# Gathering rows by chunk from one joined table, turning x0 by DMA, and splitting W1 in three

### What does this kernel compute?

```python
# ids: (1024, 39); tbl_f: (1000 to 125000, 16); f0: (39*39, 128); f1, f2: (128*39, 128)
x0 = jnp.stack([tbl_0[ids[:, 0]], ..., tbl_38[ids[:, 38]]], axis=1)     # (1024, 39, 16)
xk, outs = x0, []
for W in (f0, f1, f2):
    z = jnp.einsum('bfd,bgd->bfgd', x0, xk).reshape(b, f * g, d)
    xk = jnp.einsum('bpd,pm->bmd', z, W)                                # (1024, 128, 16)
    outs.append(xk)
z = jnp.sum(jnp.concatenate(outs, axis=1), axis=-1)                     # (1024, 384)
h = jnp.concatenate([z, dense_ctx], axis=1)
h = jnp.maximum(h @ W_top1 + b_top1, 0.0)
h = jnp.maximum(h @ W_top2 + b_top2, 0.0)
y = h @ W_top3                                                          # (1024, 1)
```

### What does the change do?

- The 39 tables are joined to one on the host. A chunk has its own ten gathers of 128 rows, four fields of 32 samples in each; the last one has three fields. The row numbers of all chunks are loaded at once, and VectorE adds each table's first row to them (`rows_of`). Three chunks are gathered ahead of the loop, later ones during it; a ring of four `emb` buffers takes the place of `emb` and `staged`.
- A chunk is stored from `emb` by three DMAs, where it was two from `staged`.
- `x0t` no longer comes from TensorE. ScalarE copies the chunk in another order (`spread`), a DMA writes it to a second scratch (`xt_dram`), and another loads it in the layout of `x0t`, 40 columns with field `f` at `10 * (f % 4) + f // 4`; three `x0t` buffers take the place of two. The column for layer 2's own sum, which was `mask` written once to `diag`, is now the 40th column of `x0t`, set to ones.
- W1 is loaded, and its high and low parts are made, in three parts of 13 fields. The load of the first chunk's rows stands ahead of W2's.
- The stores and the warm-up of TensorE stand at other places (`STORE_AT` 16 for 10, `WARM_UP` 16 for 10).

```diff
+GATHERS = -(-FIELDS // 4)
+COLS = 4 * GATHERS
+AHEAD = 4
+W1_PARTS = 3
+WARM_UP = 16
...
-STORE_AT = 10
+STORE_AT = 16
+SPREAD_AT = 12
+SECOND_STORE_AT = 5
 MULT_AT = (6, 8, 10, 12, 14, 16, 18)
 L1_AT = (0, 2, 4, 6, 8, 10, 12)
-FIELDS_AT = 8
-X0T_AT = 9
...
+def column(f):
+
+    return GATHERS * (f % 4) + f // 4
...
-        ids = sb("ids", [P, FIELDS], I32)
-        emb = sb("emb", [P, FIELDS, DIM])
-        staged = sb("staged", [P, FIELDS, DIM])
+        ids = sb("ids", [P, ALL, GATHERS], I32)
+        first = sb("first", [P, GATHERS], I32)
+        rows_of = sb("rows_of", [P, ALL, GATHERS], I32)
+        emb = sb("emb", [P, AHEAD, GATHERS, DIM])
+        spread = sb("spread", [P, DIM, GATHERS])
 
         same = sb("same", [ROWS, 2, N])
         pairs = sb("pairs", [ROWS, PAIRS, N])
-        x0_fields = sb("x0_fields", [FIELDS, N])
-        x0t = sb("x0t", [P, 2, UNITS, FIELDS])
+        x0t = sb("x0t", [P, 3, 4, UNITS, GATHERS])
...
-                wait(sp, s_xn, n)
-                sp.dma_start(x0_fields[:, :], x0_dram[c, 0:FIELDS, :]).then_inc(s_fields, LAND)
-
-            sp.dma_start(ids[:, :], ids_t[0]).then_inc(s_ids, LAND)
+
+            def load_x0t(n):
+
+                sp.wait_ge(s_xt_dram, LAND * (n + 1))
+                if n >= 3:
+                    sp.wait_ge(s_acc, dve_ops(2 * n - 5, GROUPS - 1))
+                    sp.wait_ge(s_prod, act_banks(2 * n - 5, ON_ACT[-1]))
+                    sp.wait_ge(s_diag, n - 2)
+                sp.dma_start(x0t[:, n % 3, :, :, :].rearrange("p j s k -> p (j s) k"),
+                             xt_dram[n % 2].rearrange("j s n k -> n (j s) k")
+                             ).then_inc(s_x0t[n % 3], LAND)
+
+            sp.dma_start(ids[:, :, :], t_ids).then_inc(s_ids, LAND)
+            sp.dma_start(first[:, :], t_first).then_inc(s_ids, LAND)
             sp.dma_start(mask[:, :], t_mask).then_inc(s_masks, LAND)
             sp.dma_start(ident[:, :], t_ident).then_inc(s_masks, LAND)
             sp.dma_start(ws[:, :, :], t_wu).then_inc(s_w0, LAND)
             sp.dma_start(prod[0:ROWS, 0, 0, 0:PAIRS * P],
                          t_wl.rearrange("p i m -> p (i m)")).then_inc(s_w0, LAND)
-            sp.dma_start(gram[:, 0:FIELDS, :], t_w1).then_inc(s_w1, LAND)
+            for i in range(W1_PARTS):
+                sp.dma_start(gram[:, w1_part(i), :], t_w1[:, w1_part(i), :]).then_inc(s_w1[i], LAND)
+            load_rows(0)
+            load_x0t(0)
             sp.dma_start(w2[:, :, :], t_w2).then_inc(s_w2, LAND)
             for dst, src in ((top1[:, :, :], t_top1[0:3 * P, :].rearrange("(k p) n -> p k n", p=P)),
                              (top1c[:, :], t_top1[3 * P:3 * P + CTX, :]),
                              (top2[:, :, :], t_top2.rearrange("(k p) n -> p k n", p=P)),
                              (top3[:, :], t_top3), (b1[:, :], t_b1), (b2[:, :], t_b2)):
                 sp.dma_start(dst, src).then_inc(s_top, LAND)
-            for n in range(ALL):
+            for n in range(1, ALL):
                 load_rows(n)
+                load_x0t(n)
...
-            def gather(t, f):
+            def gather(n, k):
+                if n >= AHEAD and k == 0:
+                    pool.wait_ge(s_spread, n - AHEAD + 1)
+                    pool.wait_ge(*stored(n - AHEAD))
+                m = CHUNK_B * min(4, FIELDS - 4 * k)
                 pool.indirect_dma_start(
...
+                    emb[0:m, n % AHEAD, k, :], None, t_table,
+                    bass.IndirectOffsetOnAxis(ap=rows_of[0:m, n, k:k + 1].bitcast(U32), axis=0),
+                ).then_inc(s_emb[n % AHEAD], LAND)
+
+            def gathers_at(g, u):
+                if g == 0:
+                    gather(AHEAD - 1 + u // GATHERS, u % GATHERS)
+                elif g + AHEAD < ALL and u % 2 == 0:
+                    gather(g + AHEAD, u // 2)
...
-            gathers(0, range(FIELDS))
-            gathers(1, range(AT_ONCE))
+            pool.wait_ge(s_rows, 1)
+            for n in range(AHEAD - 1):
+                for k in range(GATHERS):
+                    gather(n, k)
             for g in range(ALL):
-                t, c = g // CHUNKS, g % CHUNKS
                 for u in range(SLOTS):
-                    gathers_at(t, SLOTS * c + u)
+                    gathers_at(g, u)
                     fold(*place(SLOTS * g + u))
...
-            def turn_fields(n):
-                pe.wait_ge(s_fields, LAND * (n + 1))
-                emptied("fields", n)
-                for s in range(UNITS):
-                    mm = nc.tensor.matmul(ring("fields", n)[:, FIELDS * s:FIELDS * s + FIELDS],
-                                          x0_fields[:, P * s:P * s + P],
-                                          ident[0:FIELDS, 0:FIELDS], start=True, stop=True)
-                mm.then_inc(s_xn, 1)
...
+                if q == 0:
+                    pe.wait_ge(s_wl, fields_of(k)[-1] // (FIELDS // W1_PARTS) + 1)
...
-            turn_fields(0)
-            pe.wait_ge(s_wh, 1)
-            pe.wait_ge(s_wl, 1)
...
-                        if u == FIELDS_AT:
-                            turn_fields(g + 1)
...
             def store(n):
-                t, c = n // CHUNKS, n % CHUNKS
-                act.wait_ge(s_staged, t + 1)
+                act.wait_ge(*gathered(n))
                 wait(act, s_z1, PAIRS * (n - CHUNKS + 1))
-                wait(act, s_xn, n - CHUNKS + 1)
-                src = staged[CHUNK_B * c:CHUNK_B * c + CHUNK_B, :, :]
-                dst = x0_dram[c].rearrange("f (b i) -> b f i", i=DIM)
-                for at, m in ((0, FIELDS), (FIELDS, WRAP)):
-                    act.dma_start(dst[:, at:at + m, :], src[:, 0:m, :]
-                                  ).then_inc(s_x0_dram[c], LAND)
-
...
-            def take_x0t(n):
-                act.wait_ge(s_xn, n + 1)
+                c, a = n % CHUNKS, n % AHEAD
+                for at, k in ((0, FIELDS // 4), (FIELDS, WRAP // 4)):
+                    dst = x0_dram[c, at:at + 4 * k, :].rearrange("(k j) (b i) -> (j b) k i",
+                                                                 j=4, i=DIM)
+                    act.dma_start(dst, emb[:, a, 0:k, :]).then_inc(s_x0_dram[c], LAND)
+                rest = range(4 * (FIELDS // 4), FIELDS)
+                dst = x0_dram[c, rest[0]:FIELDS, :].rearrange("j (b i) -> (j b) i", i=DIM)
+                act.dma_start(dst, emb[0:CHUNK_B * len(rest), a, GATHERS - 1, :]
+                              ).then_inc(s_x0_dram[c], LAND)
+
+            def spread_rows(n):
+
+                wait(act, s_xt_dram, LAND * n)
                 if n >= 2:
-                    act.wait_ge(s_acc, dve_ops(2 * n - 3, GROUPS - 1))
-                nc.scalar.copy(x0t[:, n % 2, :, :].rearrange("p s f -> p (s f)"),
-                               ring("fields", n)[:, 0:UNITS * FIELDS]).then_inc(s_x0t, 1)
+                    act.wait_ge(*x0t_there(n - 2))
+                nc.scalar.copy(spread[:, :, :],
+                               emb[:, n % AHEAD, :, :].rearrange("p k i -> p i k")
+                               ).then_inc(s_spread, 1)
+                act.wait_ge(s_spread, n + 1)
+                act.dma_start(xt_dram[n % 2].rearrange("j s (b i) k -> (j s b) (i k)", i=DIM),
+                              spread[:, :, :].rearrange("p i k -> p (i k)")
+                              ).then_inc(s_xt_dram, LAND)
...
             def spread_fields(g, part):
                 if part == 0:
+                    act.wait_ge(*x0t_there(g))
                     wait(act, s_gram_ps, UNITS * (g - 1))
                 for b in (2 * part, 2 * part + 1):
-                    ins = nc.scalar.mul(diag[:, g % 2, :, 0:FIELDS, b], x0t[:, g % 2, :, :],
-                                        mask[:, b:b + 1])
+                    ins = nc.scalar.mul(diag[:, g % 2, :, :, b].rearrange("p s (j k) -> p j s k", j=4),
+                                        x0t[:, g % 3, :, :, :], mask[:, b:b + 1])
...
-            act.wait_ge(s_w1, LAND)
-            nc.scalar.copy(wh[:, :], gram[:, 0:FIELDS, :].rearrange("p a b -> p (a b)")
-                           ).then_inc(s_wh, 1)
-            stage(0)
-            store(0)
+            for i in range(W1_PARTS):
+                act.wait_ge(s_w1[i], LAND)
+                nc.scalar.copy(wh[:, P * FIELDS // W1_PARTS * i:P * FIELDS // W1_PARTS * (i + 1)],
+                               gram[:, w1_part(i), :].rearrange("p a b -> p (a b)")
+                               ).then_inc(s_wh, 1)
+                if i == 0:
+                    store(0)
+                    spread_rows(0)
             store(1)
-            store(2)
-            take_x0t(0)
+            spread_rows(1)
             take_high(0)
...
-                    if ut == STAGE_AT and t + 1 < TILES:
-                        stage(t + 1)
+                    if g == 0 and u == SECOND_STORE_AT:
+                        store(2)
+                    if u == SPREAD_AT and g + 2 < ALL:
+                        spread_rows(g + 2)
```

(95 more changed lines are left out.)

### What does the profiler show before the change?

The page is one execution under the profiler, slowest core; times in us unless marked ns, Lnnn a source line. Parts: engine busy times, 40 slices in busy tenths (PEclk is TensorE's granted clock), DMA queues, the critical chain, the costliest instruction groups (busy, mean ns, idle before and its releaser), DMA issues.

```text
span 1411.4 us, 20064 instructions
## 1 busy us (share of the span) xinstructions
PE 1326.2 (94%) x5860; PEld 1006.3 (71%) x5860; DVE 1045.1 (74%) x3243; ACT 754.0 (53%) x2578; POOL 978.6 (69%) x700
## 2 busy tenths in 40 slices
PE   0298999999999999999999999999999999999997
PEld 0166777777778777787777777787777877777776
DVE  1078788767887788867888678877888678876681
ACT  1045655546654565545555466545665556554661
POOL 7778888748885588846887488865888445553561
PEclk9999999999999999999999999999999999999998
DMA  6342222222221122211222222221222112221000
GB/s 214 71 108 61 56 62 58 51 55 55 56 56 50 45 57 64 64 46 46 57 57 56 55 48 63 53 49 46 60 64 64 40 45 58 54 54 44 1 1 1
DMA packets 110128, 79.22 MB, mean 56 GB/s; under 512 B 72162, under 2 KB 77930, under 8 KB 109764
## 3 DMA queue, kind: packets, MB, share of 16 engines
q1 hardware_dynamic: 37316, 71.30, 16.9%
q10 hardware_dynamic: 62720, 4.08, 2.7%
q0 software_dynamic: 9984, 2.58, 2.2%
HBM read 74.05 MB, written 3.87 MB: 55 GB/s over the span
## 4 chain that ended last, share of the span: by engine, by line
PE 80%; DVE 11%; POOL 4%; issue 4%; DMA 1%; ACT 0%; SPq 0%; POOLq 0%; ACTq 0%; DVEq 0%
PE ps_ring L380 52%; PE ps_l L349 13%; DVE acc L648 9%; PE ps_mlp L400 5%; PE ps_ring L389 4%; POOL emb L283 3%; PE ps_mlp L416 3%; PE ps_ring L362 2%; PE ps_mlp L425 1%; DVE x1l L620 1%; DVE pairs L614 1%; DVE sum_next L625 1%; DMA emb<-in_tbl,ids 0%; POOL prod L315 0%; DMA pairs<-x_dram 0%
## 5 line engine op out<-in xcount | busy, mean ns | idle before, releaser
L648 DVE SCALAR_TENSOR_TENSOR acc<-ps_ring,x0t,acc 128x128 f32<-128x128 f32 x2816 | 772.2, 342 | 197.9 <-PE ps_ring L380 194.3
L514 ACT ACTIVATE prod<-ps_ring,x0t 128x128 f32<-128x128 f32 x2048 | 557.9, 383 | 484.0 <-PE ps_ring L380 482.0
L315 POOL TENSOR_TENSOR prod<-prod 128x1024 f32<-128x1024 f32 x192 | 460.2, 2397 | 302.3 <-ACT prod L514 300.8
L380 PE MATMUL ps_ring<-wh,x1h 128*128 128x512 f32 (+1 forms) x1280 | 592.4, 463 | 14.2 <-DVE acc L648 9.8
L380 PE MATMUL ps_ring<-wh,x1l 128*128 128x512 f32 (+1 forms) x1280 | 499.9, 391 | 0.0
L380 PE MATMUL ps_ring<-wl,x1h 128*128 128x512 f32 (+1 forms) x1280 | 499.9, 391 | 0.0
L283 POOL DMA_INDIRECT emb<-in_tbl,ids x312 | 317.8, 1018 | 82.7 <-issue 59.8
L380 PEld LDWEIGHTS ps_ring<-wh,x1h 128*128 128x128 f32 x1280 | 241.6, 189 | 105.2 <-issue 29.0
L380 PEld LDWEIGHTS ps_ring<-wl,x1h 128*128 128x128 f32 x1280 | 243.0, 190 | 72.2 <-issue 28.9
L380 PEld LDWEIGHTS ps_ring<-wh,x1l 128*128 128x128 f32 x1280 | 241.0, 188 | 51.4
L614 DVE TENSOR_TENSOR pairs<-pairs,same 117x512 f32<-117x512 f32 x224 | 216.5, 967 | 43.0 <-DMA pairs<-x_dram 43.0
(11 more groups left out here) (33 smaller groups left out, 406.1 us busy)
## 6 DMA issues: line engine op xcount, KB each, us to landing
pairs<-x_dram SPq DMA_DIRECT2D x224, 234.0 KB
same<-x_dram SPq DMA_DIRECT2D x32, 234.0 KB
emb<-in_tbl,ids POOLq DMA_INDIRECT x312
gram<-in_w SPq DMA_DIRECT2D x1, 2496.0 KB, 10.8
w<-in_w SPq DMA_DIRECT2D x1, 2496.0 KB, 16.7
x_dram<-staged ACTq DMA_DIRECT2D x32, 78.0 KB, 2.3
x_fields<-x_dram SPq DMA_DIRECT2D x32, 78.0 KB
x_dram<-staged ACTq DMA_DIRECT2D x32, 40.0 KB, 2.4
```

What stands on the lines that cost most here:

```text
L315: nc.gpsimd.tensor_tensor(part[:, :, 0:wide], part[:, :, 0:wide], part[:, :, a * wide:(a + 1) * wide], ALU.add).then_inc(s_fold, 1)
L380: mm = nc.tensor.matmul(out, x[:, g % 2, P * s:P * s + P], w[:, cols], start=(m == 0), stop=(m == 2))
L514: ins = nc.scalar.mul(prod[:, q % 2, i, P * at:P * at + P], ring("y", j, i)[:, P * n:P * n + P], x0t[:, g % 2, 2 * h + i, f:f + 1])
L648: nc.vector.scalar_tensor_tensor(to, src, x0, to, ALU.mult, ALU.add).then_inc(s_acc, 1)
```

### How long did it take before?

| | before |
|---|---|
| median of 3 runs | 1415.19 us (1411.41 to 1415.22) |
| the profiled execution, its own time | 1413.23 us |
| its span | 1411.4 us |
| TensorE matmul busy | 1326.2 us (94%) |
| VectorE busy | 1045.1 us (74%) |
| ScalarE busy | 754.0 us (53%) |
| GpSimd busy | 978.6 us (69%) |
| TensorE's granted clock, share of full | 0.993 |

### What was expected?

The prediction took TensorE, busy 1092.30 of 1100 us, to bound the steady part, and a chain through GpSimd's gathers the start. From 1415 us it took 36 for the start and 26 for the steady part: 1353 us, range 1337 to 1372.

### Faster or slower?

The kernel now needs 5.1% less time.

The changed kernel takes 1340.95 us (median of 4 runs, 1340.43 to 1343.38), against 1413.79 us of the kernel before (4 runs, 1411.41 to 1415.22): 72.8 us less, a ratio of 0.9491 (95% interval 0.9478 to 0.9504). The predicted range held it, 4 us above its lower end.

The account below looks back on a forecast made before the run.

Parts of the forecast that it names:

- TensorE bounds the steady part, and the turn is on its path: Steady part: removing TensorE's matmuls for `x0t` saves 33 us over 31 chunks, counted as 26 after VectorE takes some back.
- The start is set by gathers and carried to the end: Start: ten gathers suffice in place of 54, layer 2 starts near 39 us in place of 77.86; 36 us saved.
- Loads at the start meet one another: Start: the prediction allowed 2.3 us for landing and 4.5 us for the store, with pair loads leaving at about 23.5 us.
- Splitting W1 between the first store and the first products holds the start up by 3 us: Start: the wh and wl parts stand between the stores and first products, so 36 us saved, not 39.
- `x0t` by DMA and ScalarE's new work hold nothing up: Steady part: ScalarE's reordering copy and two more DMA issues a chunk, and 2,048 DMA packets, come about a chunk ahead of need.
- A late `x0t`: All 32 chunks: late `x0t` or ScalarE's waits cost 3 us each beyond savings, ending about 1450 us; slower overall given 0.02.

### Why was the prediction right, and where its sizes were off?

The kernel got faster by 72.8 us from two separate causes, each measured by taking it away from the changed kernel, and a small remainder. The larger is the turn, TensorE's eight matmul instructions a chunk that made `x0t`: with as many put back on TensorE, and nothing else, the kernel took 1375.4 us in place of 1341.0, so their removal is worth 34.4 us. The other is the early start: with the first store made to wait for the rows of four chunks (40 gathers; a tile's 39 before) it took 1372.1 us, so that is worth 31.1 us. With both taken away it took 1406.2 us; the kernel before took 1412.2 us beside these runs (1413.8 when the result was measured), so 6.1 us are neither.

The forecast was 1353 us, 12 us too many: it had 8 us too few for the turn and nothing for the remainder, and 5 us too many for the start.

**TensorE bounds the steady part, and the turn is on its path: right.** The prediction read this from a busy TensorE, 1092 of 1100 us, and putting the matmuls alone back lengthened a tile of four chunks from 159.3 to 164.1 us. **The step that failed is the size of this term**: the prediction took 33 us from the turn's busy time and cut it to 26, because VectorE, which empties the banks that TensorE fills, would take some back. Nothing was taken back. VectorE had room: over the same 22 chunks it was idle for 192.3 of 910.2 us before and still for 176.6 of 877.9 us after, and TensorE's waits for it fell from 7.7 to 3.9 us over 29 chunks. The turn was worth a bit more than the busy time of its records, 1.08 us a chunk: TensorE's whole busy time grows by 1.2 us a chunk when the turn is put back. VectorE's idle time ended when TensorE delivered, so it was slack, and no reason to cut TensorE's gain.

**The start is set by gathers and carried to the end: right, with the wrong count on either side.** The prediction let the chain of waits before pass 54 gathers; it passes 39, those of one tile, and the next 15 start at 59.0 us. Its sum doesn't suffer, since the time at which the rows landed, 57.1 us, was read from the trace. It let ten gathers be enough after. Layer 2 on TensorE did start early, at 44.8 us in place of 77.9 (39 was forecast), but the path now passes 20 gathers, those of the first two chunks, and the second chunk's store: ScalarE's first copy of the layer 1 result stands behind them in its program, and VectorE waits for that chunk's pairs until 52.1 us ahead of its first accumulation. The term came out near all the same, 31.1 us by the delayed first store and 32.7 us of lead at the fifth chunk, against 36 predicted; as the path was not the one forecast, that is partly luck.

**Loads at the start meet one another: not seen.** The prediction gave a store 4.5 us. The second chunk's took 8.1 us while 3.8 MB of weights (W2 and the dense net's) were loaded; with that load moved behind the second chunk's rows, its store took 1.9 us, the third chunk's 8.7 us, and the kernel 1339.6 us, no measurable gain.

**Splitting W1 between the first store and the first products holds the start up by 3 us: not seen.** The chain of waits does not pass the split, because ScalarE's first copy of the layer 1 result waited for the second chunk's rows anyway; and with W1 loaded and split in one part the kernel took 1341.6 us, the same time.

**`x0t` by DMA and ScalarE's new work hold nothing up: right, by the trace.** A late `x0t` was the prediction's likeliest way to a slower kernel, by 3 us a chunk. ScalarE is busy for 755.5 us, 754.0 before, a load of `x0t` lands in 3.1 us (median), no engine's idle time is put down to one, and from 140 to 1300 us the only waits of TensorE are the 3.9 us for VectorE.

**The last 6 us: not predicted and only argued.** The bank of the ring that the turn held is not the cause: with bank, matmuls and ScalarE's copy put back the kernel took 1376.4 us, and a tile 164.1 us where the kernel before took 165.1. The traces point at GpSimd's gathers, now even over the chunks: before, in the first chunk of a tile, a pair product of VectorE met a GpSimd addition and took 2.19 us in place of 0.93, and TensorE waited 0.70 us. TensorE's waits for VectorE, 7.7 us in 29 chunks before and 3.9 with the matmuls put back, make up 3.8 us of the 6; no run has the old order of gathers in the new kernel, so the cause stays open.

### What carries over to other kernels?

Here a fixed price on the engine that bounds the steady part came back in full, 34.4 us for 33 of busy time. Cut such a gain only where another engine's wait would become the longer one, and look first at how much idle time that engine has, over the same chunks before and after and not over the same microseconds. For a start, follow the chain to the first engine that needs the second piece of work, not only the first: here the second chunk's rows set it, and moving one large load out of their way only moved the collision to the third chunk's.

### What did the runs show of the hardware?

- Matmuls with few columns were not cheap: in the kernel before, the turn's eight, of 39 x 128 weights against 39 x 39, took 1.01 us in a row, 126 ns each. Their weight loads are recorded at 187 ns (mean), those of 128 rows at 188 to 189 ns. The Trainium skill, "TensorE: Matmul & The Clock Gate", section "LDWEIGHTS (loading the stationary operand)", says that the load's time follows the columns of the weights and not their rows; the trace agrees.
- A VectorE product of two SBUF tensors (0.68 us alone) that began during a GpSimd addition of 2.4 us ended 0.56 us after it, in the kernel before (2.19 us long) and with the turn put back in the kernel after (0.93 us long). The Trainium skill, "SBUF — State Buffer", section "Who interferes with whom", says that a VectorE instruction with two SBUF inputs contends with a GpSimd instruction that reads SBUF, over shared ports that are an exclusive lock, and that the order of issue decides which of the two blocks; the traces agree.
- In the kernel after, issuing a store on ScalarE's queue took 4.31 us while 3.8 MB of weights were under way (median of all 0.51 us), and ScalarE's next instruction came behind it; the slowest of all its stores landed after 11.5 us (median 2.8).
